# First cross-attention: half of the query heads in three fp32r passes

### Which function is being tuned?

```python
q = (hidden_states @ Wq).reshape(B, Sq, H, D)
k = (encoder_hidden_states @ Wk).reshape(B, Skv, H, D)
v = (encoder_hidden_states @ Wv).reshape(B, Skv, H, D)
q = rmsnorm(q, gq)
k = rmsnorm(k, gk)
scores = jnp.einsum('bqhd,bkhd->bhqk', q, k) * scale
attn = jax.nn.softmax(scores, axis=-1)
out = jnp.einsum('bhqk,bkhd->bqhd', attn, v)
out = out.reshape(B, Sq, H * D)
return out @ Wo
```

### What was edited?

The queries of heads 0 to 7 stay in fp32. Those of heads 8 to 15 (steps 4 to 7) run in three fp32r passes. ScalarE rounds XT to qx_hi and the weights of these heads to x0q_hi, in two parts, ahead of its first square; VectorE subtracts for qx_lo, GpSimd for x0q_lo, which overwrites the weights in place. GpSimd does that ahead of the folded weights, and five of its int8 copies now come behind them. PSUM copies of steps 5 and 6 go from VectorE to ScalarE, and ScalarE squares steps 5 to 7 out of PSUM. Since x0q_hi lies in S6, the 3 MB load into S6 is issued behind the last query step.

```diff
-            sp.wait_ge(y_done, 1)
-            load(view(S6, 0, 6144), a["l1_o"], d_l1o)
-
             sp.wait_ge(step_mm, step_no["q0", NP - 1] + 1)
             load(S2[:], a["x1_q"], d_x1q)
+            load(view(S6, 0, 6144), a["l1_o"], d_l1o)
...
-            first_weights(range(3, N_F0))
+            for c in range(2):
+                cut = slice(512 * c, 512 * c + 512)
+                g.wait_ge(w_high, c + 1)
+                g.tensor_tensor(x0q_lo[:, :, 1024:2048][:, :, cut], xq_w[:, :, 1024:2048][:, :, cut], x0q_hi[:, :, cut].bitcast(F32),
+                                ALU.subtract).then_inc(w_low, 1)
             for c in range(NU):
-                g.wait_ge(vo_high, c + 1)
+                g.wait_ge(w_high, 2 + c + 1)
...
+            first_weights(range(3, N_F0))
...
+            def split_queries(i, between=None):
+
+                b = step("q0", i)
+                pe.wait_ge(w_low, i // 2 - 1)
+                for l in range(2):
+                    if l == 1 and between:
+                        between()
+                    cut = slice((2 * i + l) * HD, (2 * i + l + 1) * HD)
+                    hi_cut = slice((2 * i + l - 8) * HD, (2 * i + l - 7) * HD)
+                    for n, (w, x) in enumerate(((x0q_hi[:, :, hi_cut], qx_hi), (x0q_lo[:, :, cut], qx_hi), (x0q_hi[:, :, hi_cut], qx_lo))):
+                        if i == 4 and l == 0 and n in (0, 2):
+                            pe.wait_ge((q1_xhi, None, q1_xlo)[n], 1)
+                        for k in range(KD):
+                            last = mm(ps[:, b, l * CN:(l + 1) * CN], w[:, k, :], x[:, k, :], start=n == 0 and k == 0,
+                                      stop=n == 2 and k == 1, skip_group_check=True)
+                last.then_inc(step_mm, 1)
...
             for i in range(NP):
-                queries("q0", i, xq_w, (lambda: query_scales(0)) if i == 5 else None)
+                if i < 4:
+                    queries("q0", i, xq_w)
+                else:
+                    split_queries(i, (lambda: query_scales(0)) if i == 5 else None)
...
             xt_copy(1)
-
+            act.wait_ge(xt_ready, 1)
+            act_(qx_hi, XT, ACT.Copy).then_inc(q1_xhi, 1)
+            act.wait_ge(d_xq, 16)
+            act.wait_ge(U0.s_done, 4)
+            for c in range(2):
+                cut = slice(512 * c, 512 * c + 512)
+                act_(x0q_hi[:, :, cut], xq_w[:, :, 1024:2048][:, :, cut], ACT.Copy).then_inc(w_high, 1)
...
+            def squares_psum(i):
+
+                n, b, _ = STEP_AT["q0", i]
+                act.wait_ge(step_mm, n + 1)
+                act.wait_ge(q_sum, i // 2 - 1)
+                half = i % 2
+                act_(SQ[:, i // 2 % 2, 2 * half:2 * half + 2, :].rearrange("p h n -> p (h n)"), bank(b), ACT.Square).then_inc(q_sq, 1)
+                step_copy(qT[:, 2 * i:2 * i + 2, :].rearrange("p h n -> p (h n)"), ("q0", i))
 
             for i in range(NP - 1):
-                squares(i)
+                (squares if i < 5 else squares_psum)(i)
...
+            v.wait_ge(q1_xhi, 1)
+            tt(qx_lo, XT, qx_hi.bitcast(F32), ALU.subtract).then_inc(q1_xlo, 1)
             for i in range(NP - 1):
-                b = step_wait(("q0", i))
-                v.tensor_copy(qT[:, 2 * i:2 * i + 2, :].rearrange("p h n -> p (h n)"), bank(b)).then_inc(step_free[b], 1)
+                if i < 5:
+                    b = step_wait(("q0", i))
+                    v.tensor_copy(qT[:, 2 * i:2 * i + 2, :].rearrange("p h n -> p (h n)"), bank(b)).then_inc(step_free[b], 1)
```

More of the change, by code:

```diff
@@ L143, in build @@
         Y = sb("Y", [P, NT, D])
-        VT = sb("VT", [P, 2, 2 * CN])
+        VTf, VTr = two_types("VT", 4 * CN)
         Eflat = sb("E", [P, 2 * 8 * W1])
-        PT = sb("PT", [P, 1024])
+        PT, PTr = two_types("PT", 1024)
         OT, OTr = two_types("OT", 2048)
@@ L173, in build @@
         ps = ctx.enter_context(nc.psum_tensor("ps", [P, 8, 512], F32))
+        VT = view(VTf, 0, 2, 2 * CN)
+        x0q_hi, qx_hi, qx_lo = view(S6r, 2944, KD, 8 * HD), view(PTr, 0, KD, CN), view(VTr, 2 * CN, KD, CN)
         XT, a0k_w, a0v_w = view(first, 0, KD, CN), view(first, 512, KD, P), view(first, 768, KD, 16)
@@ L193, in build @@
         xq_w = x1q_w = view(S2, 0, KD, H * HD)
-        x1q_lo = view(S2r, 0, KD, H * HD)
+        x0q_lo = x1q_lo = view(S2r, 0, KD, H * HD)
         VO = S3[:].rearrange("p (q b n) -> p q b n", b=CB, n=D)
@@ L248, in build @@
         d_ctxk, gains = sem("d_ctxk"), sem("gains")
-        vo_high, vo_low, ot_high = sem("vo_high"), sem("vo_low"), sem("ot_high")
+        w_high, w_low, ot_high = sem("w_high"), sem("w_low"), sem("ot_high")
         const_v, const_g, const_a = sem("const_v"), sem("const_g"), sem("const_a")
@@ L408, in _ @@
                                 ALU.mult).then_inc(k_norm, 1)
-            first_weights(range(3, N_F0))
+            for c in range(2):
[3 more added lines that the diff above has]
+                                ALU.subtract).then_inc(w_low, 1)
             for c in range(NU):
-                g.wait_ge(vo_high, c + 1)
+                g.wait_ge(w_high, 2 + c + 1)
                 g.tensor_tensor(vo_lo[:, 4 * c:4 * c + 4], vo_w[:, 4 * c:4 * c + 4], vo_hi[:, 4 * c:4 * c + 4].bitcast(F32),
-                                ALU.subtract).then_inc(vo_low, 1)
+                                ALU.subtract).then_inc(w_low, 1)
             g.wait_ge(d_const, N_CONST)
@@ L636, in project0 @@
                     pe.wait_ge(y_read, 2)
-                    pe.wait_ge(vo_low, NU)
+                    pe.wait_ge(w_low, 2 + NU)
                 for n, (x, w) in enumerate(((ot_hi, vo_hi), (ot_hi, vo_lo), (ot_lo, vo_hi))):
@@ L1057, in _ @@
                 if i == 0:
-                    pe.wait_ge(q1_xhi, 1)
+                    pe.wait_ge(q1_xhi, 2)
                 pe.wait_ge(q1_whi, i // 2 + 1)
@@ L1064, in _ @@
                         if x is x_lo and h == 0:
-                            pe.wait_ge(q1_xlo, 1)
+                            pe.wait_ge(q1_xlo, 2)
                         for k in range(KD):
@@ L1239, in high_folded @@
                         wait_copied(act, "va0", i)
-                act_(vo_hi[:, 4 * c:4 * c + 4], vo_w[:, 4 * c:4 * c + 4], ACT.Copy).then_inc(vo_high, 1)
+                act_(vo_hi[:, 4 * c:4 * c + 4], vo_w[:, 4 * c:4 * c + 4], ACT.Copy).then_inc(w_high, 1)
+            def squares_psum(i):
[5 more added lines that the diff above has]
+                step_copy(qT[:, 2 * i:2 * i + 2, :].rearrange("p h n -> p (h n)"), ("q0", i))
             for i in range(NP - 1):
-                squares(i)
+                (squares if i < 5 else squares_psum)(i)
                 if i < NU:
@@ L1249, in _ @@
                     exp_pairs(U1, i - 5)
[L1250 to L1254, removed]
+            squares_psum(NP - 1)
             q_scales(1, 1.0 / HD, eps5)
@@ L1872, in _ @@
             second_keys()
-            v.wait_ge(q1_xhi, 1)
+            v.wait_ge(q1_xhi, 2)
             tt(x_lo.rearrange("p k n -> p (k n)"), bank(7), x_hi.rearrange("p k n -> p (k n)").bitcast(F32), ALU.subtract).then_inc(q1_xlo, 1)
```

### What does the profiler show before the change?

One profiled execution on the slowest core, in us unless ns is written; L12 is line 12 of the kernel. 1 busy time (PEld: TensorE's weight loads), 2 busy tenths in 40 slices (PEclk: granted clock), 3 DMA queues, 4 the chain that ended last, 5 costly groups with the idle time before them and its releaser, 6 DMA issues.

```text
span 231.5 us, 4500 instructions; the slowest of 8 cores (229.9 to 231.5 us)
## 1 busy us (share of the span) xinstructions
PE 214.1 (92%) x1829; PEld 164.5 (71%) x1829; DVE 136.4 (59%) x294; ACT 120.4 (52%) x230; POOL 68.0 (29%) x72
## 2 busy tenths in 40 slices
PE   7979999799999999999997889999999899997992
PEld 7443667677777995996763646888888798854992
DVE  0369997546979225457599696494324427645344
ACT  2023567375356316557377695716764464454444
POOL 1648249989400000000000000124436060194000
PEclk9999999999999999999999999999999999999998
DMA  6999995999655004500000000920000000000001
GB/s 166 213 339 314 313 331 199 283 283 319 259 153 212 3 0 147 218 0 1 3 0 6 3 0 0 272 106 0 3 0 0 0 3 0 3 1 3 0 0 45
DMA packets 3620, 24.32 MB, mean 105 GB/s; under 512 B 560, under 2 KB 1040, under 8 KB 2320
## 3 DMA queue, kind: packets, MB, share of 16 engines
q1 hardware_dynamic: 3600, 24.04, 32.8%
HBM read 23.77 MB, written 0.26 MB: 104 GB/s over the span
## 4 chain that ended last, share of the span: by engine, by line
PE 66%; ACT 14%; DVE 12%; DMA 5%; issue 2%; SPq 1%; DVEq 0%
PE ps L850 7%; PE ps L549 6%; PE ps L648 5%; DMA S<-in_a_qrot 5%; PE ps L602 5%; PE ps L979 4%; PE ps L1067 4%; PE ps L521 3%; PE ps L509 3%; PE ps L864 3%; PE ps L1028 2%; ACT S L1326 2%; PE ps L997 2%; PE ps L483 2%; PE ps L707 1%
## 5 line engine op out<-in xcount | busy, mean ns | idle before, releaser
L430 POOL TENSOR_TENSOR S_r<-S,S_r 128x1024 fp32r<-128x1024 f32 x4 | 9.6, 2401 | 103.7 <-ACT S_r L1404 103.7
L1109 ACT ACTIVATE S<-ps 128x512 f32<-128x512 f32 x36 | 21.1, 593 | 32.5 <-PE ps L483 11.9
L850 PE MATMUL ps<-HL_r,S_r 128*128 128x256 f32 x136 | 18.4, 284 | 0.8 <-ACT HL_r L1291 0.6
L850 PEld LDWEIGHTS ps<-HL_r,S_r 128*128 128x128 f32 x136 | 16.9, 189 | 1.9 <-issue 1.4
L549 PE MATMUL ps<-first,S 128*128 128x256 f32 x64 | 15.6, 387 | 0.2 <-ACT first L1113 0.2
L509 PE MATMUL ps<-S,VT 128*64 128x256 f32 x128 | 15.8, 387 | 0.0
L602 PEld LDWEIGHTS ps<-S 128*64 128x64 f32 x384 | 12.6, 137 | 3.2 <-issue 2.9
L979 PE MATMUL ps<-OT,S 128*128 128x256 f32 x64 | 14.5, 379 | 0.0
L1730 DVE SCALAR_TENSOR_TENSOR OT<-ps,late,OT 128x256 f32<-128x256 f32 (+1 forms) x14 | 6.8, 483 | 12.6 <-ACT OT L1300 12.6
L602 PE MATMUL ps<-S 128*64 128x64 f32 (+1 forms) x384 | 13.7, 224 | 0.1
L549 PEld LDWEIGHTS ps<-first,S 128*128 128x128 f32 x64 | 11.5, 190 | 2.3 <-ACT first L1113 0.5
(11 more groups left out here) (242 smaller groups left out, 495.5 us busy)
## 6 DMA issues: line engine op xcount, KB each, us to landing
S<-in_x_q SPq DMA_DIRECT2D x2, 2048.0 KB, 17.6
S<-in_x SPq DMA_DIRECT2D x1, 3072.0 KB, 13.9
S<-in_l_o SPq DMA_DIRECT2D x1, 3072.0 KB, 23.8
S<-in_x_o SPq DMA_DIRECT2D x2, 1024.0 KB, 16.2
S<-in_l_comp SPq DMA_DIRECT2D x1, 2048.0 KB, 9.0
S<-in_f SPq DMA_DIRECT2D x1, 2048.0 KB, 9.8
S<-in_x_k SPq DMA_DIRECT2D x2, 512.0 KB, 9.7
S<-in_x_v SPq DMA_DIRECT2D x1, 1024.0 KB, 13.9
```

The source lines that it names most:

```text
L430: g.tensor_tensor(x1q_lo[:, :, cut], x1q_w[:, :, cut], x1q_hi[:, :, cut].bitcast(F32), ALU.subtract).then_inc(q1_wlo, 1)
L850: last = mm(ps[:, 2 + 2 * s + j % 2, 0:CN], w[s][:, k, j * P:(j + 1) * P], x[:, k, :], start=n == 0 and k == 0, stop=n == len(gu) - 1 and ...
L1109: act_(dst, bank(b), ACT.Copy).then_inc(step_free[b], 1)
```

### What were the times without the change?

| what | value |
|---|---|
| time, median of 3 runs | 232.8 us (232.07 to 232.96) |
| the profiled execution: its time, span of its slowest core | 233.24 us, 231.5 us |
| spans of the 8 cores | 229.9 to 231.5 us |
| granted TensorE clock, mean of a core | 0.993 to 1.000 |
| busy: TensorE, VectorE, ScalarE, GpSimd | 92%, 59%, 52%, 29% |
| chain that ended last: TensorE, ScalarE, VectorE, DMA | 66%, 14%, 12%, 5% |
| query steps of the first cross-attention | from 43.5 us to 64.5 us of the span |

### Faster or slower?

The kernel needs nearly the same time, 0.42% less.

The changed kernel takes 231.89 us (median of 22 runs, 231.12 to 232.32 and one of 236.73) beside 232.69 us for the kernel before (22 runs, 231.91 to 233.46). The ratio is 0.9958, 95% interval 0.9944 to 0.9972: about 1.0 us faster; the two medians alone lie 0.80 us apart. In some executions here one die or both had a mean granted TensorE clock near 0.87 instead of 0.99 to 1.00; they are left out of the comparisons, and of a trace of such an execution only the cores above 0.99 are read, or VectorE alone where there are none.

What follows compares the result with a forecast made beforehand. The prediction took TensorE to bound the kernel between 43.5 and 64.5 us. Four faster query steps save 1.7 us, added work hides and moved PSUM copies are neutral: 232.8 - 1.7 = 231.1 us, range 230.1 to 232.2.

Steps and rivals of the forecast that it cites:

- the case that was given 0.24: Whole kernel: the changed time stays within 0.5% of the time before, chance 0.24.
- the saving of the passes: Query steps of heads 8 to 15: four steps in three fp32r passes save 1.3 to 1.8 us, all on the path.
- a wait put at nothing: GpSimd's int8 copies, moved behind its weight splits: the added and moved work should hide, with no cost counted.
- TensorE bounds the stage and the passes lie on the path: Between 43.5 and 64.5 us: TensorE's chain runs almost without a gap, so the whole saving is on the path.
- A step saves 0.33 to 0.44 us, 1.7 us in all: Each of four query steps: 0.44 us saved by the folded projection's price, 0.33 us by the second layer's queries; 1.7 us taken.
- the low bound: Four query steps together: the smallest saving forecast for the passes, 1.3 us of 1.3 to 1.8 us.
- the subtraction of 1.48 us from 1.92 us: One query step: twelve fp32r matmuls at the folded projection's price replace an fp32 step of 1.92 us, saving 0.44 us.
- The other price of the prediction: One query step: twelve matmuls take 1.59 us, priced from the second layer's queries (96 in 12.7 us), saving 0.33 us.
- What is added hides: ScalarE's copies fill 2.81 us of idle time before its first square; GpSimd's splits end ahead of their use.
- The PSUM copies moved to ScalarE are even to neutral: End of the query steps: ScalarE takes two more PSUM copies but had waited 2.54 us there, so no gain was counted.
- The idle 2.54 us of ScalarE: End of the query steps before the change: ScalarE waited 2.54 us for VectorE's copy of the sixth step.
- The rival: End of the stage: late ScalarE delays square sums and third scores some 2.5 us against 1.7, 233.6 us; no separate chance.

### Why was the prediction right in direction and too large in size?

The forecast was 231.1 us, between 230.1 and 232.2 us, with a chance of 0.70 for a gain of more than 0.5%. The kernel took 231.89 us. The gain of 0.42% fell into the case that was given 0.24. Two steps of the sum had the gain too large: the saving of the passes by 0.45 us, and a wait put at nothing that cost 0.28 us.

**What made the kernel faster** is the three fp32r passes: steps 4 to 7 take 6.26 us of the chain instead of 7.51 us. With fp32 matmuls in these four steps (on the low parts of the weights alone), and all else of the change kept, the end of the span came 187.88 us behind the first query matmul, beside 187.99 us before the change and 186.98 us with it.

**TensorE bounds the stage and the passes lie on the path: right.** The prediction read the chain from 43.5 to 64.5 us as TensorE's alone, and the saved 1.25 us did move the end of the last step, from 20.94 to 19.68 us behind the first query matmul.

**A step saves 0.33 to 0.44 us, 1.7 us in all: mis-sized.** Measured were 0.31 us a step, 1.25 us in all, below even the 1.3 us of the low bound. The step that failed is the subtraction of 1.48 us from 1.92 us. The 1.92 us belong to an fp32 step that follows the narrow score matmuls (or the square sums); a step that follows transposes takes 1.73 us in the same trace, and a step and a half behind the small transposes 2.59 us. The chain of waits of the kernel before, where L549 is an fp32 step, L491 turns keys and L580 is the small transposes:

```profile
45.50 0.44 PE ps L491 x4
45.94 1.73 PE ps L549 x8
...
58.04 0.22 PE ps L580 x2
58.26 2.59 PE ps L549 x12
```

So about 0.19 us of the 1.92 us is the change of stage, which the passes pay as well; what it consists of is not shown. Three of the four steps pay it; the third of the four follows straight behind the second and does not. The 1.48 us were read from 48 matmuls in a row of the folded projection, which can pay it once only. Like beside like is 1.73 us against 12 matmuls at 0.118 us, 1.41 us: a saving of 0.32 us. With the passes run twice over, 48 more matmuls cost 5.65 us, which is where the 0.118 us come from, and a step of 24 took 3.01 us. The other price of the prediction, 1.59 us from the second layer's queries, came close to the 1.62 us measured behind the scores; the forecast saving of 1.7 us lay near the first.

The Trainium skill, "FP8 and Floating Point Precision", section "TensorE Precision Notes", counts four passes through the array for a true fp32 matmul. By that count three single passes would take three quarters of 1.73 us, an estimate of 1.30 us. The trace agrees in direction, with a smaller gain: 0.43 us for an fp32 matmul of this shape (1.73 us / 4) and 0.118 us for an fp32r one, a factor of 3.7, and 1.41 us for the twelve.

**What is added hides: right for ScalarE's splits, right for GpSimd's subtractions only in that they stay off the path, wrong for the moved int8 copies.** The prediction only said that the copies move behind the splits, and did not ask what they meet there. They run from 62.4 to 66.7 us, on top of the divide of the second unit, which TensorE then waits for. On the eight cores the slowest divide of the kernel took 0.96 to 0.99 us instead of 0.69 us, and TensorE gave back 0.22 us. With the copies held until the softmax was done, the divide took 0.69 us and the second pairs were turned 0.23 us earlier, which shows the cause.

The subtractions, which now end at 59.0 us of the span, meet VectorE as well. A multiplication of the first softmax unit (L1686 in the changed kernel), which reads two operands from SBUF, overlapped the last of them and took 1.28 to 1.32 us on the eight cores. Before, it started 1.5 us behind the last subtraction and took 0.69 us. With the passes run twice over it also started behind the subtractions, and took 0.69 us on the cores read. In the changed kernel nothing on the path waits for it.

Within the stretch of the int8 copies VectorE's subtraction with one operand in PSUM stayed at 0.69 us and its sum with one operand at 0.68 us; only the divide, which reads two operands from SBUF, became longer, and one of the five int8 copies took 1.28 us instead of 0.82 us (shortest, median and longest, in ns):

```profile
L400 POOL CAST S_r<-HL x5: 821/823/1281, 62.4 to 65.5; 128x768 fp32r<-128x768 int8 x5
```

The Trainium skill, "SBUF — State Buffer", section "Who interferes with whom", says that a VectorE instruction with two SBUF inputs contends with a GpSimd instruction that reads SBUF, and that one with at most one SBUF input, outside VectorE's two-port modes, does not. By that rule the divide can be held up by the copies, and the rows here agree.

**The PSUM copies moved to ScalarE are even to neutral: right in that they cost nothing, wrong in that they gain nothing.** The gain hangs on them. With them back on VectorE, and the passes kept, the second pairs were turned 23.83 us behind the first query matmul, beside 23.82 us before the change: TensorE waited 1.15 us for a square that waited for VectorE's late copy. The idle 2.54 us of ScalarE that the prediction quoted was the sign of this wait; before the change TensorE was slow enough to hide it. Some 0.6 us of that lateness is the slow multiplication just told, an estimate from its 1.28 us; how much the moved copies would be worth without it was not measured. The change held the move while its gain was put at nothing, so that the forecast came near is in part luck.

**The rival** (ScalarE late at the end of the stage, 233.6 us) did not come: behind the last step TensorE's square sums wait 0.25 us for ScalarE, as before.

The sum as measured: -1.25 us for the passes, +0.22 us for the wait on the divide, +0.06 us between there and the end of the projection, -0.97 us in all, beside the 1.0 us that the ratio gives. The 0.06 us lie in the turning of the second pairs itself: its four matmuls take 0.66 us of the chain behind the wait, and 0.60 us before the change and with the copies held, where TensorE does not wait.

### What carries over to other kernels?

When a stage is priced by the rows of another one, check what runs ahead of each: a step behind narrow matmuls carried 0.2 us that a long run of other matmuls did not show, and this made a saving of 1.25 us look like 1.7 us. When an engine on the path gets faster, a helper that was idle and waiting beside it can be the next bound, so look at what ends its idle time and move that work too. When work is put off on GpSimd because nobody needs it soon, look at what VectorE does at the new place: a two-operand instruction on the path can pay for it.

### What did the hardware show beyond the expectation?

The price of an fp32r matmul with 256 columns in a stream is 0.118 us, and of the fp32 one 0.43 us, 3.7 times as much, so three fp32r passes take 18% less time than fp32 here. A GpSimd int8 copy and a VectorE divide that overlapped both became longer, by 0.46 us and 0.27 us. A VectorE multiplication of two SBUF operands that overlapped a GpSimd subtraction took 1.28 to 1.32 us instead of 0.69 us.
